# A chain over pairs of tiles in layer 2's sums, the identity folded into the self weights, and weight rows gathered in layer 1

### Which function is being tuned?

```python
def sage_conv(x, src, dst, Wl, Wr, b):            # 100000 nodes, 25000 edges, dst sorted
    agg = segment_sum(x[src], dst, n)
    deg = segment_sum(ones, dst, n)
    return (agg / clip(deg, 1)) @ Wl.T + x @ Wr.T + b

h = relu(batchnorm(sage_conv(x, ..0)))            # 64 -> 128
h = relu(batchnorm(sage_conv(h, ..1))) + h        # 128 -> 128
x = layernorm(x + sage_conv(h, ..2))              # 128 -> 64, "layer 2"
# relational layer: one 64x64 weight for each of 32 edge types
out = sum over r of segment_sum((x[src] @ rel_weight[r]) * (edge_type == r), dst) / in_degree
x = layernorm(x + out + x @ self_weight + bias)
```

### Which lines change?

Three things change. In layer 2, `GroupSums` becomes `PairSums`: a pair of tiles takes 3 products with its own matrices and 2 with Q, and the sums of a pair are copied out of PSUM (`kept`, four tiles wide) before the next pair's carry; a group has two such copies where it had one. The first pair's carry stands directly behind the additions, ahead of `turn_x1` and `second`. `means` reads the copies in SBUF. Second, the identity is added to the self weights Ws2 once, so that `own_sum` is one operation and not two. Third, the 114 gathers of relational weights go from bn1 to layer 1, two or three behind each group's gathers, with that loop unrolled; bn1 gathers the sums of three groups in four where it gathered one in two, and layer 2 gathers the fourth.

```diff
+class PairSums:
+    def select(self, eng, g, slot, turn):
+        eng.wait_ge(self.loaded[slot], 16 * turn + 16)
+        for i in range(2):
+            ...
+            eng.tensor_scalar(self.R[:, slot, i, 0:2, :]..., first, cols(self.dst_col, t, 1), None,
+                              ALU.is_equal).then_inc(self.selected, 1)
+            eng.tensor_scalar(self.R[:, slot, i, 2, :], second, cols(self.dst_col, t + 1, 1), None,
+                              ALU.is_equal).then_inc(self.selected, 1)
+            eng.tensor_scalar(self.Q[:, slot, i, :], first, cols(self.prev_last, t, 1), None,
+                              ALU.is_equal).then_inc(self.selected, 1)
+    def add(self, eng, g, slot, i, message):
+        ...
+        eng.matmul(self.place(i, 0), self.R[:, slot, i, 0, :], message(2 * i), start=True, stop=False)
+        eng.matmul(self.place(i, 1), self.R[:, slot, i, 1, :], message(2 * i), start=False, stop=False)
+        eng.matmul(self.place(i, 1), self.R[:, slot, i, 2, :], message(2 * i + 1), start=False, stop=False)
+    def carry(self, eng, g, slot, i):
+        eng.wait_ge(self.copied, 2 * g + i + 1)
+        last = self.kept[:, slot, 1, :] if i else self.kept[:, 1 - slot, J - 1, :]
+        for k in range(2):
+            ins = eng.matmul(self.place(i, k), self.Q[:, slot, i, k * P:(k + 1) * P], last, start=False, stop=k == 1)
+        ins.then_inc(self.summed, 1)
+    def keep(self, eng, g, slot, i):
+        eng.wait_ge(self.summed, 2 * g + i + 1)
+        ...
+        eng.tensor_copy(self.kept[:, slot, 2 * i:2 * i + 2, :],
+                        self.sums[:, i, 0:2 * self.width].rearrange("p (k f) -> p k f", k=2)).then_inc(self.copied, 1)
+    def means(self, eng, g, slot, to, weight_col):
+        eng.wait_ge(self.copied, 2 * g + 3)
+        eng.tensor_tensor(to, self.kept[:, slot], ..., ALU.mult).then_inc(self.read, 1)
 ... layer 1, GpSimd
-                loop_from(eng, 2, E_GROUPS, 2, gather)
+                for h in range(2, E_GROUPS):
+                    gather(h, h % 2, h // 2)
+                    for n in range((h - 2) * W_TILES // (E_GROUPS - 2), (h - 1) * W_TILES // (E_GROUPS - 2)):
+                        weights(n)
+                eng.wait_ge(w_got, 16 * W_TILES)
 ... bn1
-        PRE = range(0, E_GROUPS, 2)
+        PRE = [g for g in range(E_GROUPS) if g % RING < 3]
-                for n in range(R_TILES // 2):
-                    eng.indirect_dma_start(rel_W[:, n, :], None, weight_rows, ...
 ... layer 2, TensorE
                         eng.wait_ge(c_O, g + 2)
-                        runs.add(eng, g, g % 2, lambda i: msg[:, g % 2, i, :])
+                        for i in range(2):
+                            runs.add(eng, g, g % 2, i, lambda j: msg[:, g % 2, j, :])
+                        runs.carry(eng, g, g % 2, 0)
                     if has(g - 2):
                         turn_x1(g - 2)
                     if has(g + 1):
                         second(g + 1)
                     if has(g):
-                        runs.carry(eng, g, g % 2)
+                        runs.carry(eng, g, g % 2, 1)
 ... layer 2, VectorE
+                eng.tensor_tensor(Ws2[:], Ws2[:], ident[:], ALU.add).then_inc(s_own, 1)
 ...
-                    eng.tensor_tensor(y[:, g % 2], pY[:, 0:J * OUT]..., x1[:, g % RING], ALU.add).then_inc(c_Y, 1)
-                    eng.wait_ge(c_Y, g + 2)
-                    eng.tensor_tensor(y[:, g % 2], y[:, g % 2], bias_all, ALU.add).then_inc(s_y, 1)
+                    eng.tensor_tensor(y[:, g % 2], pY[:, 0:J * OUT]..., bias_all, ALU.add).then_inc(s_y, 1)
 ...
                     if has(g + 1):
                         residual_t(g + 1)
+                    if has(g):
+                        runs.keep(eng, g, g % 2, 0)
+                    if has(g + 1):
                         runs.select(eng, g + 1, (g + 1) % 2, (g + 1) // 2)
 ... own_sum(g - 3), factors(g - 1), residual(g + 1)
                     if has(g):
-                        runs.keep(eng, g, g % 2)
+                        runs.keep(eng, g, g % 2, 1)
                         moments(g)
```

More of the change, by code:

```diff
@@ L298, in means, with __init__, load, start_vector @@
             .then_inc(self.read, 1)
+class PairSums:
+    def __init__(self, makers, dst_rows, dst_col, prev_last, width, sums=None):
+        sb, psum, sem, ring = makers
+        self.dst_rows, self.dst_col, self.prev_last, self.width = dst_rows, dst_col, prev_last, width
+        self.dst_tile = sb("run_dst_tile", [P, 2, GROUP], I32)
+        self.R = sb("run_R", [P, 2, 2, 3, P])
+        self.Q = sb("run_Q", [P, 2, 2, 2 * P])
+        self.kept = sb("run_kept", [P, 2, J, width])
+        self.sums = sums if sums is not None else psum("run_sums", 2)
+        self.loaded = [sem(f"run_loaded{i}") for i in range(2)]
+        self.selected = sem("run_selected")
+        self.summed = sem("run_summed")
+        self.copied = sem("run_copied")
+        self.read = sem("run_read")
+    def load(self, eng, g, slot):
+        eng.dma_start(self.dst_tile[:, slot, :], self.dst_rows[g:g + 1].rearrange("a c -> (a c)").partition_broadcast(P))\
+            .then_inc(self.loaded[slot], 16)
+    def start_vector(self, eng):
+        eng.memset(self.kept[:, 1, J - 1, :], 0.0).then_inc(self.copied, 1)
+        eng.sem_inc(self.read, 2)
+    def select(self, eng, g, slot, turn):
+        eng.wait_ge(self.loaded[slot], 16 * turn + 16)
+        for i in range(2):
+            first, second = self.dst_tile[:, slot, 2 * i * P:(2 * i + 2) * P], self.dst_tile[:, slot, (2 * i + 1) * P:(2 * i + 2) * P]
+            t = g * J + 2 * i
+            eng.tensor_scalar(self.R[:, slot, i, 0:2, :].rearrange("p k c -> p (k c)"), first, cols(self.dst_col, t, 1), None,
+                              ALU.is_equal).then_inc(self.selected, 1)
[3 more added lines that the diff above has]
+                              ALU.is_equal).then_inc(self.selected, 1)
+    def place(self, i, k):
+        return self.sums[:, i, k * self.width:(k + 1) * self.width]
+    def add(self, eng, g, slot, i, message):
+        pair = 2 * g + i
+        eng.wait_ge(self.selected, 6 * g + 3 * i + 3)
+        if pair >= 2:
+            eng.wait_ge(self.copied, pair)
+        eng.matmul(self.place(i, 0), self.R[:, slot, i, 0, :], message(2 * i), start=True, stop=False)
[9 more added lines that the diff above has]
+        eng.wait_ge(self.summed, 2 * g + i + 1)
+        if i == 0:
+            eng.wait_ge(self.read, g + 1)
+        eng.tensor_copy(self.kept[:, slot, 2 * i:2 * i + 2, :],
+                        self.sums[:, i, 0:2 * self.width].rearrange("p (k f) -> p k f", k=2)).then_inc(self.copied, 1)
+    def means(self, eng, g, slot, to, weight_col):
+        eng.wait_ge(self.copied, 2 * g + 3)
+        eng.tensor_tensor(to, self.kept[:, slot], cols(weight_col, g * J, J).unsqueeze(2).to_broadcast([P, J, self.width]),
+                          ALU.mult).then_inc(self.read, 1)
@@ L1261, in gnn_program @@
         statD = keep("statD", [P, (D_GROUPS + 1) * 6])
+        W_TILES = R_TILES // 2
+        rel_W = keep("rel_W", [P, W_TILES, OUT])
+        weight_rows = rel_weights.rearrange("r i o -> (r i) o")
         with ExitStack() as ctx:
@@ L1281, in gnn_program @@
                 sem(n) for n in ("e_transposed", "e_zT", "e_h0", "e_relu", "e_msgT", "e_msg"))
-            s_begun = sem("s_begun")
+            s_begun, w_got = sem("s_begun"), sem("w_got")
             block = ctx.enter_context(nc.Block())
@@ L1351, in gather, with weights @@
                             .then_inc(gathered[slot], 16)
+                def weights(n):
+                    eng.indirect_dma_start(rel_W[:, n, :], None, weight_rows,
+                                           bass.IndirectOffsetOnAxis(ap=weight_row[:, n:n + 1], axis=0))\
+                        .then_inc(w_got, 16)
                 gather(0, 0, 0)
                 gather(1, 1, 0)
-                loop_from(eng, 2, E_GROUPS, 2, gather)
+                for h in range(2, E_GROUPS):
[3 more added lines that the diff above has]
+                eng.wait_ge(w_got, 16 * W_TILES)
             @block.tensor
@@ L1494, in _ @@
                     group(g, g % 2, g // 2)
-        PRE = range(0, E_GROUPS, 2)
+        PRE = [g for g in range(E_GROUPS) if g % RING < 3]
         early = ExitStack()
-        rel_W = keep("rel_W", [P, R_TILES // 2, OUT])
-        weight_rows = rel_weights.rearrange("r i o -> (r i) o")
         A_pre = early.enter_context(nc.sbuf_tensor("A_pre", [P, len(PRE) * J, HID], F32))
@@ L1519, in gnn_program @@
             c_h1, c_v1, s_copy = sem("c_h1"), sem("c_v1"), sem("s_copy")
-            w_got, a_got = sem("w_got"), sem("a_got")
+            a_got = sem("a_got")
             s_dve, s_var, s_std = sem("s_dve"), sem("s_var"), sem("s_std")
@@ L1556, in _ @@
             def _(eng):
-                for n in range(R_TILES // 2):
-                    eng.indirect_dma_start(rel_W[:, n, :], None, weight_rows,
```

(55 more changed lines are left out.)

### What does the profiler show before the change?

How to read it: one execution, slowest core, us unless ns; L and a number is a source line. 1 busy time by engine, 2 the same in 40 slices (tenths; PEclk the granted TensorE clock), 3 DMA queues, 4 the chain that set the end, 5 groups by cost and what they waited for, 6 DMA issues and landing times. The chain is left out here.

```text
span 2872.1 us, 57806 instructions
## 1 busy us (share of the span) xinstructions
PE 2601.3 (91%) x15133; PEld 1973.0 (69%) x15133; DVE 1864.0 (65%) x6542; ACT 1460.0 (51%) x5646; POOL 1709.2 (60%) x1824
## 2 busy tenths in 40 slices
PE   2898999879999998999889999899999999999991
PEld 1786878774555554444368888677777778888891
DVE  2656555654555554333468888678888878888870
ACT  0111111115555554444334444389999997777730
POOL 0877757744434432777577777444444427777776
PEclk9999999999999999999989999899999999999955
DMA  4675858664555554768677777434444444443330
GB/s 149 182 220 149 220 152 219 185 172 142 162 165 155 160 166 126 204 211 233 194 221 233 228 233 229 151 93 117 114 115 114 113 96 117 119 119 107 100 96 21
DMA packets 488097, 452.58 MB, mean 158 GB/s; under 512 B 167578, under 2 KB 381561, under 8 KB 486931
## 3 DMA queue, kind: packets, MB, share of 16 engines
q1 hardware_dynamic: 316593, 287.04, 33.2%
q10 hardware_dynamic: 116448, 101.58, 11.6%
q0 software_dynamic: 54848, 61.56, 10.2%
HBM read 287.20 MB, written 163.96 MB: 157 GB/s over the span
## 5 line engine op out<-in xcount | busy, mean ns | idle before, releaser
L2373 POOL DMA_INDIRECT tail_A<-agg,tail_ue x228 | 218.6, 959 | 252.2 <-DMA tail_ue<-u_by_rel 186.5
L1349 POOL DMA_INDIRECT layer_Z<-agg,layer_idx x196 | 186.6, 952 | 276.2 <-DMA layer_Z<-x_src 227.5
L875 ACT ACTIVATE sums_xT<-sums_pRel,b_pair 128x256 f32<-128x256 f32 x196 | 92.6, 473 | 477.4 <-PE sums_pRel L939 461.1
L1474 DVE BATCH_NORM_STATS2 statD<-layer_pH 128x512 f32 (+1 forms) x196 | 136.6, 697 | 218.9 <-PE layer_pH L1374 218.9
L858 POOL DMA_INDIRECT sums_Z<-in_x,sums_dst_i x196 | 204.5, 1043 | 81.8 <-issue 61.4
L1786 PEld LDWEIGHTS tail_pU<-U_h,tail_dh 128*128 128x128 f32 x1568 | 236.7, 191 | 20.5
L2385 POOL DMA_INDIRECT tail_M<-msg_by_rel,rel_pos x196 | 188.0, 959 | 98.7 <-issue 57.3
L2030 POOL DMA_INDIRECT u_by_rel<-layer_ue,rel_pos x196 | 197.2, 1006 | 69.9 <-issue 62.3
L1786 PE MATMUL tail_pU<-U_h,tail_dh 128*128 128x128 f32 x1568 | 238.4, 275 | 0.0
L1782 PE MATMUL tail_pU<-U_x,tail_xT 128*128 128x256 f32 (+1 forms) x784 | 234.3, 381 | 0.0
L2397 POOL DMA_INDIRECT out<-tail_M,out_idx x196 | 196.7, 1004 | 62.5 <-issue 61.5
(11 more groups left out here) (377 smaller groups left out, 7146.6 us busy)
## 6 DMA issues: line engine op xcount, KB each, us to landing
layer_run_dst_tile<-dst_flat SPq DMA_DIRECT2D x98, 256.0 KB
h_dst<-bn_h SPq DMA_DIRECT2D x98, 256.0 KB
sums_xd<-in_x SPq DMA_DIRECT2D x195, 128.0 KB
xT_dense<-sums_xT ACTq DMA_DIRECT2D x195, 128.0 KB
layer_xT<-xT_dense SPq DMA_DIRECT2D x195, 128.0 KB
out<-tail_o SPq DMA_DIRECT2D x195, 128.0 KB
tail_xT<-xT_dense ACTq DMA_DIRECT2D x187, 128.0 KB
sums_run_dst_tile<-dst_flat SPq DMA_DIRECT2D x49, 256.0 KB
```

Source lines behind the costliest of these rows:

```text
L1349: eng.indirect_dma_start(Z[:, slot, j, IN:P], None, agg0, bass.IndirectOffsetOnAxis(ap=idx[:, slot, j:j + 1], axis=0))\
L2373: eng.indirect_dma_start(A[:, slot, j, :], None, agg2, bass.IndirectOffsetOnAxis(ap=ue[:, slot, j, OUT:].bitcast(I32), axis=0))\
```

### What were the times without the change?

| what | us |
|---|---|
| median of 3 runs (2871.0 to 2873.61) | 2872.41 |
| profiled execution, its own time | 2873.77 |
| span of the profile | 2872.1 |
| bn1's transposes, first to last | 1145.1 to 1418.7 |
| layer 2's first own-sum product to its last | 1455.3 to 1842.4 |
| start of one group's `add` to the next one's, in layer 2 | 1655.50 to 1663.53 |
| TensorE busy of 50 us at 1650 (layer 2) | 49.52 |
| VectorE, GpSimd busy of the same 50 us | 43.84, 39.53 |
| TensorE, GpSimd busy of 50 us at 1000 (layer 1) | 49.45, 19.99 |

### Faster or slower?

Run time stayed within half a per cent, down by 0.48%.

| | before | after |
|---|---|---|
| median of 7 runs, us | 2872.41 (2866.99 to 2879.71) | 2856.05 (2853.18 to 2865.42) |
| after / before, from all the runs (the medians alone give 0.9943) | | 0.9952, 95% interval 0.9935 to 0.9969 |
| profiled execution, span, us | 2873.77, 2872.1 | 2862.71, 2861.0 |

A forecast was written before the change was run, and what follows sets the result against it. The prediction took a chain through VectorE to set layer 2's group: -0.91, +0.42 and +0.17 leave -0.32 us, -15 us over 48 groups. With bn1 -3 us and layer 1 about nothing, it forecast 2854 us, 8 times in 10 within 2841 to 2864.

The forecast's parts named there:

- Four products fewer: Layer 2: were TensorE alone the bound, this would save 0.9 us a group and the kernel would end near 2825 us.
- four additions off the chain: Layer 2's chain through VectorE: four additions leave it, -0.91 us a group.
- the first carry moved ahead of the second layer's products: Layer 2: the first pair's carry, half of four carry products' 0.83 us, now stands ahead of `second`, +0.42 us a group.
- the means behind a finished, wider copy: Layer 2, VectorE: means need the sums' copy finished and twice as wide, estimated 0.28 us instead of 0.13, +0.17 us.
- the chain through ReLU, residual, means and statistics: Layer 2: a second chain, through VectorE, closes in the same 8.03 us, and the group goes by what it keeps.
- The shorter own sum: Layer 2, VectorE: `own_sum` falls where VectorE waited for `relu` and brings nothing more.
- bn1, -3 us: bn1: 148 gathers instead of 214 end some 80 us sooner, but the wider ones are left, -3 us.
- Layer 1, about nothing: Layer 1 is TensorE's and GpSimd is busy two fifths of it, so the weight gathers should cost about nothing.

### Why the time came out as forecast, and which steps did not hold

The time was forecast at 2854 us, within 2841 to 2864; it is 2856.05 us, 0.9952 of before (0.9935 to 0.9969). The main cause lies in layer 2: with sums over pairs of tiles a group has six additions on the chain that sets its time, where it had ten, and part of that came back as other steps on the chain grew. Its 48 group distances went from 384.9 to 370.3 us, 0.304 us a group. They stayed there (370.1 and 369.8 us) when each of the other two parts of the change was undone alone.

**Four products fewer would be worth 0.9 us a group only if TensorE alone set the group.** The forecast was that it does not, and the runs bear that out. After the change TensorE's products stood idle 0.56 us in the group compared, waiting for VectorE's copy of the messages. Two idle products of 0.45 us in all, put between the first carry and the transposes of x1, made the group 0.43 us longer; put behind the last products of the group, they made it no longer (7.706 for 7.715 us). So what counts is whether work lies on the chain additions, second-layer products, ReLU, residual, copy of the sums, means, residual sum, statistics, message copy, next additions.

The Trainium skill's page "Perfetto Trace Analysis", section "Identifying Performance Opportunities", says that improving a kernel generally means improving its most-contended engine. Over 300 us of layer 2 before the change TensorE's products were busy 297 us and VectorE 262 us; TensorE's weight loads, whose busy share that page takes, beside the share of peak FLOPs, as the measure of this engine's headroom, were busy 253 us. So its products looked fuller than the engine was, and a cut of 0.89 us a group in them gave 0.30 us. The same page, under "Optimization Strategies", says that, where TensorE is idle, the engines that block the critical path are the ones to optimize; that agrees with the run in which one dependence taken out of VectorE gave another 0.22 us a group (2842.07 us for the kernel, 0.9912 of before).

**The terms.** Forecast: four additions off the chain, -0.91; the first carry moved ahead of the second layer's products, +0.42; the means behind a finished, wider copy, +0.17; together -0.32 us a group. Two groups, before and after, give this:

| step on the chain, us | before | after | change | forecast |
|---|---|---|---|---|
| first addition to the transposes of x1 | 2.28 | 1.83 | -0.45 | -0.49 |
| transposes of x1 to `residual` | 2.96 | 2.96 | 0 | 0 |
| `residual` to the copy of the sums | 0.61 | 0.61 | 0 | 0 |
| copy of the sums to the means | 0.13 | 0.39 | +0.26 | +0.17 |
| means to the statistics | 0.91 | 0.91 | 0 | 0 |
| statistics to the message copy | 0.66 | 0.53 | -0.13 | 0 |
| message copy to the next addition | 0.48 | 0.46 | -0.02 | 0 |
| sum | 8.03 | 7.69 | -0.34 | -0.32 |

In the first row the additions went from 2.28 to 1.39 us, -0.89, and the moved carry added 0.44. Over all 48 distances the mean change is -0.304 us.

Two steps missed, by nearly as much and in opposite directions. The forecast had the chain through ReLU, residual, means and statistics close in 8.03 us, the same as TensorE's own sequence. That was not so: the message copy of before began 0.03 us after TensorE's last products of the group ended, and 0.66 us after the statistics; free of that wait it is 0.53 us. So before the change the group went by TensorE's products up to the last ones, the message copy behind them, and the next additions, which began 0.48 us after that copy did; the chain through the statistics was about 0.13 us shorter. Even then TensorE was not full: the additions' weight loads stood idle 0.31 us a group, until the copy. The change shortened TensorE's sequence by more, and the second chain became the limit. This is read from the two traces; no run tried it on the kernel before. And the copy-to-means term was 0.26 us, not 0.17: reading the sums from PSUM again brought the distance from 0.39 to 0.20 us, so 0.19 us is the wait for the copy's result and 0.07 us its greater width. That the sum came within 0.02 us of the forecast is luck, as the two misses nearly cancel; and so in part is the total, as the terms outside layer 2 did not come as forecast.

**The shorter own sum brings nothing.** With the two operations of before put back, the group took 7.710 us, as with one. It lies where VectorE waits for ReLU, up to 0.41 us a group, and the second operation filled that wait.

**bn1, -3 us.** Not shown: the two traces differ by 1.8 us, and undoing the move did not give that back. Between 1290 and 1410 us, the stretch that the forecast went by, TensorE's wait for loads did fall, from 9.5 to 5.4 us; over the rest of bn1 it rose, from 15.2 to 17.5 us. With the weight rows gathered in bn1 again, layer 1's loop and the gathers of sums as before, and all else as changed, the kernel took 2855.35 us, 0.9948 of before (0.9933 to 0.9962), and bn1's transposes 270.3 us from first to last, inside the 269.0 to 271.9 us of the five traces with the gathers moved. TensorE's wait for loads there was 22.6 us, as with the move (22.9). The 273.7 us of the one trace before lies higher; what moves it from run to run is not settled.

**Layer 1, about nothing.** From its first gather to bn1's first transpose it took 500.0 and 501.3 us without the weight gathers and 501.1 to 503.2 us with them; GpSimd had the room, 189 us busy of 460 before and 296 after. Not foreseen at all was the way into the tail, from layer 2's last store to the first dense product: 8.9 and 9.1 us without the moved gathers, 12.1 to 13.2 us with them. As a whole the move of the gathers changed nothing that can be measured: the kernel took 0.9952 of before with it and 0.9948 without, and the intervals, 8 to 10 us wide, overlap. A cost or a gain of 4 us would not show in them.

### What carries over to other kernels?

When an engine looks full, work out every chain through the loop as it will be after the cut: the longest one sets the time. Here the chain through VectorE had 0.13 us of slack and became 0.21 us shorter itself (-0.45, +0.26, -0.02), so of 0.89 us cut on TensorE 0.34 us came back in the groups compared, 0.30 us over all. When an operation is put between two others on such a chain, or made to wait for a result that it used not to need, charge that in the same sum; here the moved carry and the wait for the copy took back 0.44 and 0.26 us. The cheapest test of a chain is to put the same idle work once on it and once behind it.

### What the chip showed beyond that

On VectorE, with the means read from PSUM, the means needed nothing of the copy of 128 columns in front of them, and they began 0.20 us after it began, before its recorded 0.28 us had ended. In the changed kernel the means read the copy's result, and they began after 0.39 us. That is 0.11 us after the copy's recorded end, so on one engine the price of reading what the instruction in front has written was 0.19 us a group here.

The end of layer 2 shows a cost that comes with the moved gathers: VectorE's first instruction of the tail waited 6.4 to 7.0 us on TensorE's sequencer in the five traces with moved weight gathers, and 3.3 and 3.5 us in the two without. The cause stays open: that part of the change moves the weight rows, unrolls layer 1's loop and moves gathers of sums at once, and none of these was tried alone.
